# Four heads of attention in 32 rows: first and second scores of two pairs as four row tiles, maxima added by a product with ones

## The chip, the cores and the metric

The kernel runs on all 8 cores of one Trainium2 chip, each with 8 of the 64 items and the same program. The metric is the device time of the slowest core in microseconds, the median over runs.

## What is computed

Everything is fp32. Per item, x is 128 x 160 and the context 120 x 96. Two blocks follow each other; the change is in the attention of the first one, which is computed twice (over itself, then over the context):

```python
def _attn(x, ctx, wq, wk, wv, wo, bo, heads):          # heads 20, 8 wide each
    q, k, v = x @ wq, ctx @ wk, ctx @ wv               # split into heads
    sim = einsum("bhid,bhjd->bhij", q, k) * scale
    a = softmax(sim, axis=-1)
    return einsum("bhij,bhjd->bhid", a, v) @ wo + bo   # heads joined
h1 = _ln(x, n1_g, n1_b);  x = _attn(h1, h1, ...) + x   # self: 128 keys
h2 = _ln(x, n2_g, n2_b);  x = _attn(h2, context, ...) + x   # cross: 120 keys
h3 = _ln(x, n3_g, n3_b);  a, g = split(h3 @ ff_w1 + ff_b1)
x = a * gelu(g) @ ff_w2 + ff_b2 + x
# then a second block (8 heads of 20, two attention branches, output projection), left as it is
```

## The kernel before

**Items, duos, pairs.** The first attention counts 16 items (J): 8 for self, 8 for cross. Two items are a duo (8 of them), and a duo has five *pairs* (`SLOTS`), 40 in all. A pair is two groups of four heads, 1024 columns of scores. Pairs 0 to 3 of a duo are the first sixteen heads of its two items; the tail (pair 4) holds the last four heads of both.

**One pair, step by step.** `project_qk` (TensorE, L562 and L563, for the keys of cross L559) makes queries and keys of the pair in one bank, with each group of four heads at a half of 64 rows; ScalarE copies them out (L392, L393), writing ones into four spare rows of the keys by a bias. GpSimd masks the keys (`place_blocks`, L338): four copies side by side, each with the rows of one head kept. `scores1` (L592) multiplies queries by that, two row tiles of 64 rows, into `S1` (two banks). VectorE takes the negative maximum over keys (`reduce_max`, L441). `join_max` (L602, L603) adds, in a bank, the transposed queries and the transposed maxima, so that the maxima land in the four spare rows; VectorE masks the result (`place_queries`, L448). `scores2` (L613), again two row tiles of 64 rows, gives the transposed scores with the maximum already subtracted in `S2`, and ScalarE takes the exponential (L414) into `pT`. `weighted` multiplies it by the values (L629) and by ones for the sums (L634), both in four column tiles of 32, once two pairs are there; `weighted_tail` (L648) does both for the tail in one product. VectorE divides (L484, L486). `project_out` (L660, L661) closes the duo.

**Order.** It is written by hand, one queue per engine. `stages` calls `order(i, d, phase)` for stage i = 5d + phase. In stage i TensorE issues: maxima of pair i+1, first scores of i+2, second scores of i, then a weighted product in phases 0, 2 and 4, the projection of pair i+4, and one of turning h, projecting values, projecting the output. There is one `S1` and one `S2`: the next first scores wait for the reduce, the next second scores for the exponential.

**Around it.** Before stage 0, loads and the first normalisation. On GpSimd also the normalisations, the biases, and the splitting of the feed-forward's weights in stages 10 to 24 (`midway`). After the last pair come the rest of the normalisations, interleaved with the turning of h for the feed-forward (`tensor_ahead`, L902, L903), whose first product is L918. Its products are fp32r, 512 columns (L918 to L921).

Of the kernel before, what the change touches and what calls it, by code (L numbers as in the profile page):

```python
# [68 lines left out]
ATTENTION_PIECES = [("wq", 512), ("wk", 512), ("wv", D), ("wo", D), ("wo_tail0", D), ("wo_tail1", D)]  # L69
SELF_TAIL_PIECES = [("wq", 512), ("wk", 512), ("wv", D)]  # L70
CROSS_TAIL_PIECES = [("wq", 512)]
MARK_PIECES = [("mask", 4), ("ones_rows", 1), ("ones", 128)]
# [176 lines left out]
def attention(nc, ctx, M):  # L249
# [11 lines left out]
    def sem(name):  # L261
# [4 lines left out]
    mask, ones_rows, ones = (M.marks.piece(name) for name in ("mask", "ones_rows", "ones"))  # L266
# [3 lines left out]
    qT, kT = sb("qT", [128, SLOTS, N]), sb("kT", [128, SLOTS, N])  # L270
    kB, qB = sb("kB", [128, 2, 4, N]), sb("qB", [128, 2, 4, N])
    negmax = sb("negmax", [N, 2, 2, 64])
# [5 lines left out]
    qk_done, qk_ready, kB_ready, s1_done, max_ready = (  # L278
        sem(n) for n in ("qk_done", "qk_ready", "kB_ready", "s1_done", "max_ready"))
    t_done, qB_ready, s2_done, p_ready = (sem(n) for n in ("t_done", "qB_ready", "s2_done", "p_ready"))  # L280
# [5 lines left out]
    QK, QM, PV, MISC = M.ps[4:8]  # L286
# [9 lines left out]
    def pair_items(n):  # L296

        d, s = divmod(n, SLOTS)
        return (2 * d, 2 * d + 1) if s == TAIL else (2 * d + s // 2,)
# [17 lines left out]
    def zero(pool):  # L317
        pool.memset(h[:, :, D:256], 0.0).then_inc(zeroed, 1)
        pool.memset(negmax[:, :, :, :], 0.0).then_inc(zeroed, 1)
        pool.memset(aT_tail[:, :, :], 0.0).then_inc(zeroed, 1)  # L320

    def gpsimd(pool, rstd_at_start, midway):
# [9 lines left out]
        def place_blocks(n):  # L332

            pool.wait_ge(qk_ready, n + 1)
            if n >= 2:
                pool.wait_ge(s1_done, n - 1)
            nk = pair_keys(n)
            pool.tensor_tensor(kB[:, n % 2, :, 0:nk], kT[:, n % SLOTS, 0:nk].unsqueeze(1).broadcast_to([128, 4, nk]),  # L338
                               mask.unsqueeze(2).broadcast_to([128, 4, nk]), ALU.mult).then_inc(kB_ready, 1)
# [7 lines left out]
        def order(i, d, phase):  # L347
            at(place_blocks, i + 3, PAIRS)
            if phase == 0:
                at(normalise, 2 * d + 3, J)  # L350
            elif phase == 2:
                at(add_bias, 2 * d, J)
                at(add_bias, 2 * d + 1, J)
                at(reciprocal_deviation, d - 2, DUOS - 2)
            elif phase == 4:
                at(normalise, 2 * d + 4, J)
            midway(i)

# [3 lines left out]
        pool.wait_ge(zeroed, 3)  # L362
# [4 lines left out]
        normalise(1)  # L367
        pool.memset(vpad[:, :, :, :], 0.0).then_inc(zeroed, 1)
# [3 lines left out]
        stages(order, -3, PAIRS)  # L372
# [3 lines left out]
    def scalar(act, first, last):  # L376
        def copy_hT(j):
            act.wait_ge(h_turned, j + 1)
            if j >= 4:

                act.wait_ge(qk_done, SLOTS * ((j - 4) // 2) + SLOTS)
# [4 lines left out]
        def copy_qk(n):  # L386

            act.wait_ge(qk_done, n + 1)
            if n >= SLOTS:
                act.wait_ge(s2_done, n - SLOTS + 1)  # L390
            nk = pair_keys(n)
            act.activation(qT[:, n % SLOTS, :], QK[:, 0:N], ACT.Copy)  # L392
            act.activation(kT[:, n % SLOTS, 0:nk], QK[:, N:N + nk], ACT.Identity, bias=ones_rows).then_inc(qk_ready, 1)  # L393

        def copy_v(j):
            act.wait_ge(v_done, j + 1)
            if j == 0:
                act.wait_ge(zeroed, 4)
            if j >= 4:
                act.wait_ge(pv_done, 3 * ((j - 4) // 2) + 3)  # L400
# [5 lines left out]
        def exps(n):  # L406

            act.wait_ge(s2_done, n + 1)
            if n >= 4:

                d, s = divmod(n - 4, SLOTS)
                act.wait_ge(pv_done, 3 * d + s // 2 + 1)
# [3 lines left out]
        def order(i, d, phase):  # L416
            at(exps, i, PAIRS)
            at(copy_qk, i + 4, PAIRS)
            if phase == 0:
                at(copy_hT, 2 * d + 2, J)  # L420
            elif phase == 1:
                at(copy_v, 2 * d + 1, J)
            elif phase == 2:
                at(copy_hT, 2 * d + 3, J)
            elif phase == 4:
                at(copy_v, 2 * d + 2, J)

        if first < 0:
            act.wait_ge(M.marks.loaded, 16)
# [4 lines left out]
    def vector(dve, first, last):  # L434
        def reduce_max(n):
# [3 lines left out]
            nk = pair_keys(n)  # L439
            src = S1[:, :].rearrange("p (a m n) -> p a m n", a=2, m=4)[:, :, :, 0:nk]  # L440
            dve.tensor_reduce(negmax[:, n % 2, :, 32:36], src, AX.X, ALU.max, negate=True).then_inc(max_ready, 1)  # L441

        def place_queries(n):

            dve.wait_ge(t_done, n + 1)
            if n >= 2:
                dve.wait_ge(s2_done, n - 1)
            dve.tensor_tensor(qB[:, n % 2, :, :], QM[:, 0:N].unsqueeze(1).broadcast_to([128, 4, N]),  # L448
                              mask.unsqueeze(2).broadcast_to([128, 4, N]), ALU.mult).then_inc(qB_ready, 1)
# [19 lines left out]
        def divide(w):  # L469

            d, part = divmod(w, 3)
            dve.wait_ge(pv_done, w + 1)
            if part < 2:
                j, rows, sums = 2 * d + part, 128, PV[:, N:2 * N]
# [13 lines left out]
        def order(i, d, phase):  # L488
            at(place_queries, i + 1, PAIRS)
            at(reduce_max, i + 2, PAIRS)  # L490
            if phase == 0:
                at(divide, 3 * d - 1, 3 * DUOS)
            elif phase == 1:
                for step in (statistics, aggregate):
                    at(step, 2 * d - 4, J - 4)
                    at(step, 2 * d - 3, J - 4)
            elif phase == 2:
                at(divide, 3 * d, 3 * DUOS)
            elif phase == 3:
                at(residual, 2 * d - 2, J)  # L500
                at(residual, 2 * d - 1, J)
                at(normalise, 2 * d - 4, J - 4)
                at(normalise, 2 * d - 3, J - 4)
            else:
                at(divide, 3 * d + 1, 3 * DUOS)

        def renormalise(d):
# [5 lines left out]
        if first < 0:  # L513
            dve.wait_ge(zeroed, 3)
            dve.wait_ge(M.marks.loaded, 16)
        stages(order, first, last)
        if last == PAIRS:
            divide(3 * DUOS - 1)
            renormalise(DUOS - 2)
        elif last > PAIRS:  # L520
            renormalise(DUOS - 1)
# [3 lines left out]
    def misc_free(pe, d):  # L525

        pe.wait_ge(hT_ready, 2 * d + 6)

    def tensor(pe, first, last, between):
        def turn(j):  # L530
            pe.wait_ge(h_step, 2 * (j + 1))
            if j >= 2:

                pe.wait_ge(v_ready, j - 1)
            elif j == 1:
                pe.wait_ge(hT_ready, 1)
# [3 lines left out]
        def project_qk(n):  # L540

            s, items = n % SLOTS, pair_items(n)
            cross = items[0] // B
            W, T = weights[cross], tails[cross]
            if n in (0, PAIRS // 2):
# [4 lines left out]
            pe.wait_ge(hT_ready, items[-1] + 1)  # L550
            if n >= 1:
                pe.wait_ge(qk_ready, n)
            kinds = (2, 3) if s == TAIL else (s % 2,)
            ends = (0, len(items) - 1)
# [1147 lines left out]
```

## Time and profile before

| | us |
|---|---|
| median of 3 runs | 372.64 |
| lowest, highest | 372.07, 374.92 |
| time of the profiled execution | 374.03 |
| span of its slowest core (core 3) | 372.3 |
| spans of the eight cores | 367.4 to 372.3 |

The page and the trace are of core 3 in that one execution. A timeline row gives start, duration, engine, line, operation, output and input tiles, rows*columns of the weights for TensorE, partitions x elements, and the count of instructions merged into the row. [...]

### The profile page before, as it was taken

What the parts mean: (1) busy time and instruction counts of PE and PEld (TensorE: products, weight loads), DVE (VectorE), ACT (ScalarE), POOL (GpSimd) and SP (SyncE); (2) the same over time, 40 slices, a digit from 0 to 9 for tenths busy, and PEclk for the clock granted to TensorE, in tenths of its full rate; (3) what the DMA queues carried; (4) which work ended last, traced back from release to release, by engine and by line L of the source; (5) the groups of instructions that cost most, each with busy time, mean ns of one, the idle gap of its engine ahead of it and who ended that gap; (6) DMA issues with size and microseconds to landing.
All of it is one profiled execution on the core that took longest, in us unless ns stands there. A gap on an engine that the chain in (4) does not pass through costs nothing.

```text
span 372.3 us, 8660 instructions; the slowest of 8 cores (367.4 to 372.3 us)
## 1 busy us (share of the span) xinstructions
PE 340.0 (91%) x3280; PEld 249.0 (67%) x3280; DVE 200.8 (54%) x445; ACT 157.1 (42%) x515; POOL 135.7 (36%) x239
## 2 busy tenths in 40 slices
PE   0579999999999999999999844999999999999995
PEld 0447667686666666766667533787977777777774
DVE  3254555556566666565665552342336566656673
ACT  0304333233324343333433412332368777776781
POOL 4253554335546456444345155311222203320200
PEclk9999999999999999999999985899999999999997
DMA  6990000000000000000000000000000000000000
GB/s 135 261 332 20 2 4 0 8 2 2 2 0 2 4 0 3 2 4 2 2 2 0 2 3 0 0 2 0 2 1 2 2 10 11 11 10 3 11 10 19
DMA packets 3609, 8.21 MB, mean 22 GB/s; under 512 B 464, under 2 KB 2768, under 8 KB 3312
## 3 DMA queue, kind: packets, MB, share of 16 engines
q1 hardware_dynamic: 3568, 7.66, 7.3%
q8 instruction: 27, 0.44, 0.5%
q14 instruction: 14, 0.11, 0.1%
HBM read 7.00 MB, written 0.66 MB: 21 GB/s over the span
## 4 chain that ended last, share of the span: by engine, by line
PE 89%; DMA 4%; DVE 2%; POOL 1%; issue 1%; ACT 1%; SPq 1%; POOLq 0%; ACTq 0%
PE scores L592 11%; PE scores L613 9%; PE bank L562 6%; PE scores L1352 4%; PE bank L629 4%; PE scores L1349 4%; PE bank L563 4%; DMA VEC<-in_vectors 4%; PE scores L1365 4%; PE bank L634 4%; PE bank L933 3%; PE bank L1402 3%; PE bank L603 2%; PE bank L602 2%; PE bank L648 2%; PE bank L1324 2%
## 5 line engine op out<-in xcount | busy, mean ns | idle before, releaser
L414 ACT ACTIVATE pT_a<-scores 128x1024 f32<-128x1024 f32 (+1 forms) x40 | 41.0, 1025 | 79.1 <-PE scores L613 79.1
L338 POOL TENSOR_TENSOR kB_a<-kT_a,marks_sb 128x512 f32<-128x512 f32 (+1 forms) x40 | 40.5, 1012 | 91.6 <-ACT kT_a L393 91.5
L441 DVE TENSOR_REDUCE negmax_a<-scores 128x8 f32<-128x1024 f32 (+1 forms) x40 | 47.6, 1190 | 12.1 <-PE scores L592 11.9
L592 PE MATMUL scores<-kB_a,qT_a 64*128 64x512 f32 (+1 forms) x160 | 45.3, 644 | 3.7 <-POOL kB_a L338 3.7
L1137 ACT ACTIVATE pT_a<-scores,negmax_l 128x116 f32<-128x116 f32 (+1 forms) x128 | 44.7, 355 | 7.7 <-DVE negmax_l L1203 6.6
L1203 DVE TENSOR_REDUCE negmax_l<-scores 96x2 f32<-96x256 f32 (+1 forms) x64 | 26.2, 410 | 28.4 <-PE scores L1349 15.4
L448 DVE TENSOR_TENSOR qB_a<-bank,marks_sb 128x512 f32<-128x512 f32 x40 | 27.6, 690 | 25.7 <-PE bank L603 25.7
L613 PE MATMUL scores<-qB_a,kT_a 64*128 64x512 f32 (+1 forms) x160 | 41.2, 591 | 0.0
L484 DVE RECIPROCAL rec_a<-bank 128x128 f32<-128x128 f32 (+1 forms) x24 | 23.0, 958 | 31.0 <-PE bank L634 24.8
L392 ACT ACTIVATE qT_a<-bank 128x128 f32<-128x128 f32 x40 | 11.1, 276 | 53.1 <-PE bank L563 33.1
L613 PEld LDWEIGHTS scores<-qB_a,kT_a 64*128 64x128 f32 (+1 forms) x160 | 15.0, 183 | 17.3 <-issue 17.1
L562 PE MATMUL bank<-hT_a,self_pack_sb 128*128 128x128 f32 x96 | 22.2, 316 | 3.5 <-ACT hT_a L383 2.8
L1137 ACT ACTIVATION_READ_ACCUMULATOR pT_a<-scores,negmax_l 128x1 f32 (+1 forms) x128 | 25.0, 196 | 0.0
L562 PEld LDWEIGHTS bank<-hT_a,self_pack_sb 128*128 128x128 f32 x96 | 15.8, 207 | 13.5 <-issue 13.5
L1084 POOL COPY xpad_l<-X 128x160 f32<-128x160 f32 x8 | 2.6, 320 | 53.2 <-PE bank L1402 53.2
L629 PEld LDWEIGHTS bank<-pT_a,vpad_a 128*32 128x32 f32 (+1 forms) x512 | 13.0, 109 | 12.2 <-issue 12.2
L1349 PE MATMUL scores<-qk_l,caq_l 128*96 128x256 f32 x64 | 19.9, 398 | 0.7 <-ACT pT_a L1137 0.7
L563 PE MATMUL bank<-hT_a,self_tail_sb 128*128 128x128 f32 x96 | 20.0, 293 | 0.0
L1097 POOL TENSOR_TENSOR kB_l<-keys_l,quad 128x928 f32<-128x928 f32 x8 | 13.9, 1733 | 16.4 <-ACT keys_l L1118 16.4
L1352 PE MATMUL scores<-kB_l,qk_l 128*128 128x116 f32 x128 | 19.4, 283 | 0.3 <-ACT pT_a L1137 0.3
L873 DVE SCALAR_TENSOR_TENSOR f_f<-scores,ff_pack_sb,gate_f 128x512 f32<-128x512 f32 x10 | 7.5, 751 | 21.5 <-ACT gate_f L863 21.5
L1352 PEld LDWEIGHTS scores<-kB_l,qk_l 128*128 128x128 f32 x128 | 16.7, 191 | 2.9 <-issue 1.4
(169 smaller groups left out, 738.5 us busy)
## 6 DMA issues: line engine op xcount, KB each, us to landing
ff_pack_sb<-in_ff_pack SPq DMA_DIRECT2D x1, 1685.0 KB, 19.1
last_pack_sb<-in_last_pack SPq DMA_DIRECT2D x1, 1360.0 KB, 21.2
self_pack_sb<-in_self_pack SPq DMA_DIRECT2D x1, 832.0 KB, 9.0
cross_pack_sb<-in_cross_pack SPq DMA_DIRECT2D x1, 832.0 KB, 15.5
VEC<-in_vectors SPq DMA_DIRECT2D x1, 640.0 KB, 14.1
out<-yt_l SPq DMA_DIRECT2D x8, 80.0 KB, 1.6
X<-in_x SPq DMA_DIRECT2D x1, 480.0 KB, 12.2
ctxT<-in_ctxT SPq DMA_DIRECT2D x1, 360.0 KB, 14.8
```

The lines of the kernel that those rows point to most:

```text
L338: pool.tensor_tensor(kB[:, n % 2, :, 0:nk], kT[:, n % SLOTS, 0:nk].unsqueeze(1).broadcast_to([128, 4, nk]), mask.unsqueeze(2).broadcast_to ...
L414: act.activation(pT[0:nk, n % 4, :], S2[0:nk, :], ACT.Exp, scale=scale).then_inc(p_ready, 1)
L441: dve.tensor_reduce(negmax[:, n % 2, :, 32:36], src, AX.X, ALU.max, negate=True).then_inc(max_ready, 1)
L448: dve.tensor_tensor(qB[:, n % 2, :, :], QM[:, 0:N].unsqueeze(1).broadcast_to([128, 4, N]), mask.unsqueeze(2).broadcast_to([128, 4, N]), AL ...
L562: pe.matmul(out, W.piece(which)[:, cols], hT[:, j % 4, 0, :], start=(e == ends[0]), stop=False)
L563: last = pe.matmul(out, T.piece(which)[:, cols], hT[:, j % 4, 1, :], start=False, stop=(e == ends[1]))
L592: last = pe.matmul(S1[:, 512 * a:512 * a + 512].rearrange("p (m n) -> p m n", m=4)[:, :, 0:nk], qT[rows, n % SLOTS, :], kB[rows, n % 2, :, ...
L613: last = pe.matmul(S2[0:nk, 512 * a:512 * a + 512], kT[rows, n % SLOTS, 0:nk], qB[rows, n % 2, :, :].rearrange("p m n -> p (m n)"), start= ...
L629: pe.matmul(PV[32 * c:32 * c + 32, 0:N], vpad[0:nk, u, 4 * c + m, :], pT[0:nk, slot, at:at + N], start=(m == 0), stop=(m == 3), skip_group ...
L1137: last = act.activation(p[0:rows, u, c, at:at + cols], S[c % 2][0:rows, at:at + cols], ACT.Exp, bias=negmax[0:rows, m:m + 1], accum_out=su ...
L1349: last = pe.matmul(bank[0:C, 0:256], caq[:, j, r, :], qk[:, u, :], start=True, stop=True)
L1352: last = pe.matmul(bank[:, 128 * s:128 * s + NE], qk[:, u, T2 * s:T2 * s + N], kB[:, u, r, NE * s:NE * s + NE], start=True, stop=True)
```

## The change

The four spare rows go. A group of four heads now fills just 32 rows, so a projection leaves four groups (sixteen heads) in 128 rows, and even and odd pairs lie in different halves.

- `project` makes queries and keys of sixteen heads of an item at once, three times a duo instead of five; the last four heads of both items go through `project_tails`, as products of 32 columns in four column tiles. GpSimd masks both keys and queries, three copies each a duo (`place_keys`, `place_queries`).
- `scores(n1, n2)` issues the first scores of pair i+3 and the second scores of pair i, alternating, as four row tiles of 32 rows (i and i+3 lie in different halves). The maxima are no longer in the contraction: two more row tiles in fp32r multiply ones by `maxB` and accumulate onto `S2`.
- `join_max` becomes `turn_max`, one transpose, and VectorE masks only the maxima (`place_max`, 64 partitions, written as fp32r).
- `weighted` is split into `values` and `sums`, in phases 2, 3 (first item) and 4, 0 (second item); the tail moves to phase 1.
- One stage more of lookahead (the pipeline starts at stage -6), and another order at the end: all turns for the feed-forward and their low parts come ahead of `renormalise`. The weights are packed without padding (the `self_pack` from 1664 to 960 columns).

The core of the diff:

```diff
-ATTENTION_PIECES = [("wq", 512), ("wk", 512), ("wv", D), ("wo", D), ("wo_tail0", D), ("wo_tail1", D)]
+ATTENTION_PIECES = [("wq", D), ("wk", D), ("wv", D), ("wo", D), ("wo_tail0", D), ("wo_tail1", D)]
...
+        def project_tails(d, cross, W, T):
+
+            r, nk = rows_of(SLOTS * d + TAIL), keys(2 * d)
+            quads = [(which, e, (64 - r if which == "wk" else r) + 32 * e) for which in ("wq", "wk") for e in range(2)]
+            for part in range(2):
+                for which, e, q in quads:
+                    u = (2 * d + e) % 4
+                    out = QK[q:q + 32, 2 * N:2 * N + (nk if which == "wk" else N)]
...
-        def scores1(n):
...
-        def join_max(n):
...
-        def scores2(n):
...
+        def scores(n1, n2):
...
+            if one:
+                pe.wait_ge(kB_ready, unit_of(n1) + 1)
+                if n1 >= 1:
+                    pe.wait_ge(max_ready, n1)
+            if two:
+                pe.wait_ge(qB_ready, unit_of(n2) + 1)
+                pe.wait_ge(maxB_ready, n2 + 1)
+                if n2 == 0:
+                    pe.wait_ge(zeroed, 5)
+                else:
+                    pe.wait_ge(p_ready, n2)
             for a in range(2):
+                if one:
+                    (own, blocks, _), nk, r = operands(n1), pair_keys(n1), rows_of(n1) + 32 * a
+                    first = pe.matmul(S1[:, 512 * a:512 * a + 512].rearrange("p (m n) -> p m n", m=4)[:, :, 0:nk],
+                                      own[r:r + 32, 0, :], blocks[r:r + 32, :, 0:nk], start=True, stop=True,
+                                      tile_position=(r, 0))
+                    if a == 1:
+                        first.then_inc(s1_done, 1)
+                if two:
+                    (own, _, blocks), nk, r = operands(n2), pair_keys(n2), rows_of(n2) + 32 * a
+                    pe.matmul(S2[0:nk, 512 * a:512 * a + 512], own[r:r + 32, 1, 0:nk],
+                              blocks[r:r + 32, :, :].rearrange("p m n -> p (m n)"), start=True, stop=False,
+                              tile_position=(r, 0))
+            if two:
+                for a in range(2):
+                    nk, r = pair_keys(n2), rows_of(n2) + 32 * a
+                    last = pe.matmul(S2[0:nk, 512 * a:512 * a + 512], all_ones[r:r + 32, 0:nk],
+                                     maxB[r:r + 32, :, :].rearrange("p m n -> p (m n)"), start=False, stop=True,
+                                     tile_position=(r, 0))
+                last.then_inc(s2_done, 1)
+
+        def turn_max(n):
 
             pe.wait_ge(max_ready, n + 1)
             if n >= 1:
+                pe.wait_ge(maxB_ready, n)
+            pe.transpose(MT[:, 0:N], negmax[:, n % 2, :], M.ident[:, :]).then_inc(t_done, 1)
...
         def order(i, d, phase):
+            if phase == 1:
+                at(turn, 2 * d + 3, J)
             elif phase == 3:
+                at(project_v, 2 * d + 1, J)
+            scores(i + 3, i)
+            if phase == 0:
+                at(sums, 2 * d - 1, J)
+            elif phase == 1:
+                at(values_tail, d - 1, DUOS)
+            elif phase == 2:
+                at(values, 2 * d, J)
+            elif phase == 3:
+                at(sums, 2 * d, J)
+            else:
+                at(values, 2 * d + 1, J)
+                at(project, 3 * d + 5, 3 * DUOS)
+            at(turn_max, i + 2, PAIRS)
+            if phase == 0:
+                at(project, 3 * d + 3, 3 * DUOS)
+            elif phase == 1:
+                at(project_v, 2 * d, J)
+            elif phase == 2:
+                at(project, 3 * d + 4, 3 * DUOS)
+            elif phase == 3:
                 at(project_out, d - 1, DUOS)
+            else:
+                at(turn, 2 * d + 4, J)
...
-            attn.vector(dve, -2, 37)
+            attn.vector(dve, -3, PAIRS)
             ffn.vector_ahead(dve, 0, 1)
-            attn.vector(dve, 37, 38)
+            attn.vector(dve, PAIRS, PAIRS + 1)
             ffn.vector_ahead(dve, 1, 2)
...
+            attn.vector(dve, PAIRS + 1, PAIRS + 2)
+            ffn.vector_ahead(dve, 2, ffn.Q)
+            attn.renormalise(dve, DUOS - 2)
+            attn.vector(dve, PAIRS + 2, PAIRS + 5)
+            attn.renormalise(dve, DUOS - 1)
```

On VectorE a stage now issues: in phase 4 the residuals, the reduce of pair i+3, a division in phases 0, 1 and 3, the masked maxima of pair i+2, then normalisation (phase 1) or statistics (phase 4).

## Rows read from the trace of the kernel before

**Rows 1.** The page: TensorE busy in the span, and its granted clock.

```profile
PE 340.0 (91%) x3280; PEld 249.0 (67%) x3280; DVE 200.8 (54%) x445; ACT 157.1 (42%) x515; POOL 135.7 (36%) x239
...
PEclk9999999999999999999999985899999999999997
```

**Rows 2.** The page: the chain that ended last, by engine.

```profile
PE 89%; DMA 4%; DVE 2%; POOL 1%; issue 1%; ACT 1%; SPq 1%; POOLq 0%; ACTq 0%
```

**Rows 3.** Stretches: length, busy us (instructions) of PE, PEld, DVE, ACT, POOL, clock, DMA.

```profile
74.50:100.05 25.55, 25.55 (x293) 18.20 (x291) 14.82 (x25) 8.97 (x19) 12.57 (x22) 1.00 0.01 2
138.70:162.10 23.40, 23.40 (x278) 16.25 (x280) 14.60 (x25) 8.49 (x19) 12.15 (x22) 1.00 0.01 2
209.30:225.00 15.70, 10.48 (x190) 7.82 (x189) 7.50 (x20) 3.96 (x7) 6.44 (x16) 0.88 0.01 2
```

**Rows 4.** Timeline of TensorE in one self duo: start, duration, line.

```profile
74.49 1.08 PE L629 MATMUL bank<-pT_a,vpad_a 128*32 128x128 f32 x32
...
75.39 1.06 PE L634 MATMUL bank<-pT_a,marks_sb 128*32 128x128 f32 x32
...
76.38 0.49 PE L562 MATMUL bank<-hT_a,self_pack_sb 128*128 128x128 f32 x2
...
77.37 0.44 PE L581 MATMUL bank<-self_pack_sb,hT_a 128*128 128x160 f32 x2
...
77.92 0.38 PE L602 MATMUL bank<-qT_a,ident 128*128 128x128 f32 x2
...
78.45 1.13 PE L592 MATMUL scores<-kB_a,qT_a 64*128 64x512 f32 x4
...
79.42 1.02 PE L613 MATMUL scores<-qB_a,kT_a 64*128 64x512 f32 x4
...
80.37 0.30 PE L648 MATMUL bank<-pT_a,vpad_a 128*32 128x128 f32 x2
...
81.38 0.49 PE L562 MATMUL bank<-hT_a,self_pack_sb 128*128 128x128 f32 x2
...
83.27 0.27 PE L537 MATMUL bank<-ident,h_a 128*128 128x128 f32 x1
...
83.49 0.39 PE L602 MATMUL bank<-qT_a,ident 128*128 128x128 f32 x2
...
96.49 0.44 PE L660 MATMUL bank<-self_pack_sb,aT_a 128*128 128x160 f32 x2
...
97.58 0.38 PE L602 MATMUL bank<-qT_a,ident 128*128 128x128 f32 x2
```

**Rows 5.** Timeline of TensorE in the feed-forward, fp32r products.

```profile
242.37 0.39 PE L920 MATMUL scores<-hT_f,w_low_f 128*128 128x512 f32 x1
242.60 0.40 PE L921 MATMUL scores<-hsT_f,w1s_f 128*128 128x512 f32 x1
```

**Rows 6.** Timeline of VectorE in the same self duo.

```profile
76.51 0.96 DVE L484 RECIPROCAL rec_a<-bank 128x128 f32<-128x128 f32 x1 [1.54 <-PE bank L634]
...
78.56 0.69 DVE L448 TENSOR_TENSOR qB_a<-bank,marks_sb 128x512 f32<-128x512 f32 x1 [0.77 <-PE bank L603]
...
79.63 1.23 DVE L441 TENSOR_REDUCE negmax_a<-scores 128x8 f32<-128x1024 f32 x1 [0.38 <-PE scores L592]
```

**Rows 7.** Timelines of ScalarE and GpSimd in the same self duo.

```profile
74.61 1.02 ACT L414 ACTIVATE pT_a<-scores 128x1024 f32<-128x1024 f32 x1 [2.92 <-PE scores L613]
...
84.08 1.04 POOL L338 TENSOR_TENSOR kB_a<-kT_a,marks_sb 128x512 f32<-128x512 f32 x1 [1.93 <-ACT kT_a L393]
```

**Rows 8.** TensorE at stage 0, and the page: the load of the self pack.

```profile
29.46 1.13 PE L592 MATMUL scores<-kB_a,qT_a 64*128 64x512 f32 x4
...
self_pack_sb<-in_self_pack SPq DMA_DIRECT2D x1, 832.0 KB, 9.0
```

**Rows 9.** TensorE: last second scores; first product of the third feed-forward tile.

```profile
214.28 1.12 PE L613 MATMUL scores<-qB_a,kT_a 64*120 64x512 f32 x4
...
237.59 0.48 PE L918 MATMUL scores<-hT_f,w_high_f 128*128 128x512 f32 x1
```

More of the change, by code:

```diff
@@ L371, in gpsimd @@
         pool.wait_ge(M.vectors_loaded, 16)
[L372 removed]
+        stages(order, -SLOTS, PAIRS)
     def scalar(act, first, last):
@@ L469, in divide @@
         def divide(w):
[L471 to L474, printed above, removed]
+            d, e = divmod(w, 3)
+            dve.wait_ge(pv_done, 5 * d + min(2 * e + 2, 5))
+            if e < 2:
+                j, rows, sums = 2 * d + e, 128, PV[:, N:2 * N]
                 if j >= 4:
@@ L549, in project_qk @@
                 pe.wait_ge(M.ctx_loaded, 16)
[L550 to L554, printed above, removed]
-            for which, out in (("wq", QK[:, 0:N]), ("wk", QK[:, N:N + pair_keys(n)])):
-                for e, (j, kind) in enumerate(zip(items, kinds)):
-                    cols = slice(128 * kind, 128 * kind + 128)
+            pe.wait_ge(hT_ready, 2 * d + min(e + 1, 2))
@@ new lines, in project @@
+            if w >= 1:
+                pe.wait_ge(qk_ready, w)
+            if e == 2:
+                project_tails(d, cross, W, T)
+                return
+            j, nk = 2 * d + e, keys(2 * d)
+            for which, out in (("wq", QK[:, 0:N]), ("wk", QK[:, N:N + nk])):
+                if cross and which == "wk":
+                    last = pe.matmul(out, W.piece("wk", C)[:, 0:128], M.ctxT[:, j % B, :], start=True, stop=True)
+                    continue
+                pe.matmul(out, W.piece(which)[:, 0:128], hT[:, j % 4, 0, :], start=True, stop=False)
+                last = pe.matmul(out, T.piece(which)[:, 0:128], hT[:, j % 4, 1, :], start=False, stop=True)
@@ L558, in project_qk @@
+            last.then_inc(qk_done, 1)
+        def project_tails(d, cross, W, T):
[5 more added lines that the diff above has]
+                    out = QK[q:q + 32, 2 * N:2 * N + (nk if which == "wk" else N)]
                     if cross and which == "wk":
-                        last = pe.matmul(out, W.piece("wk", C)[:, cols], M.ctxT[:, j % B, :], start=(e == ends[0]),
-                                         stop=(e == ends[1]))
+                        if part == 0:
+                            last = pe.matmul(out, W.piece("wk", C)[:, 128:160], M.ctxT[:, (2 * d + e) % B, :], start=True,
+                                             stop=True, skip_group_check=True)
@@ L561, in project_qk @@
                         continue
-                    pe.matmul(out, W.piece(which)[:, cols], hT[:, j % 4, 0, :], start=(e == ends[0]), stop=False)
-                    last = pe.matmul(out, T.piece(which)[:, cols], hT[:, j % 4, 1, :], start=False, stop=(e == ends[1]))
+                    last = pe.matmul(out, (W, T)[part].piece(which)[:, 128:160], hT[:, u, part, :], start=(part == 0),
+                                     stop=(part == 1), skip_group_check=True)
             last.then_inc(qk_done, 1)
```

377 lines of the change are left out of this document (186 added, 191 removed).

## The prediction

> **What bounds the kernel now.** I read the page first, then the chain of work that ended last, the table of stretches, and last the timeline of each engine over one duo of the first attention. On the page [rows 1] the reader is to see TensorE busy for 340.0 of 372.3 us at a granted clock of nine to ten tenths. The chain [rows 2] says the same in another way: 89% of it is TensorE, so what shortens TensorE's queue shortens the kernel until another engine takes over. The stretches [rows 3] show where the change can act: a duo (five pairs) of self attention takes 25.55 us with TensorE busy for all of it, one of cross attention 23.40 us, likewise full. In the same stretches VectorE works 14.82 and 14.60 us, ScalarE 8.97 and 8.49, GpSimd 12.57 and 12.15. So up to the end of the eighth duo the time is a plain sum over TensorE's queue, and the others have at least 8.8 us of slack a duo. The third stretch, the way into the feed-forward, is different: 15.70 us with TensorE busy for 10.48, so there latency counts.
>
> **The old duo as a sum.** Widths are differences of starts in [rows 4]: values 0.90 and sums 0.99, projection of a pair 0.99, projection of values 0.55, adding the maxima 0.53, first scores 0.97, second scores 0.95, the tail's product 1.01, projection of the tail pair 1.89, the turning of h 0.22, output projection 1.09. With their counts: 2x1.89 + 4x0.99 + 1.89 + 2x0.55 + 5x0.53 + 5x1.92 + 1.01 + 2x0.22 + 1.09 = 25.52, against 25.55 read. The sum closes, so I may reprice its terms.
>
> Three prices come out of it. A matmul with 128 moving columns costs (1.89 - 0.99)/4 = 0.225 us. Going from one shape of tile to another costs about 0.09 on leaving and 0.09 on entering (0.99 - 4x0.225; 0.53 - 2x0.225; sums 0.99 against values 0.90). And tiles side by side are free: values is 16 matmuls of four column tiles in 0.90 us, 0.056 each, a quarter of 0.225; first scores is two row tiles of 512 columns in 0.97, where one alone would be about 4x0.225 = 0.90. Of the 0.97 and 0.95 some 0.1 each is entering and leaving, so a run of two streams for 0.86.
>
> **The change, part by part (self duo).**
> 1. Scores. Two runs of two row tiles (1.92 a pair) become one run of four. No row shows four row tiles at once. Bounds: fully side by side 0.86 of streaming plus 0.1 for entering and 0.1 for leaving, 1.06; two by two, 0.97 + 0.95 = 1.92. I take 1.06, because two row tiles cost what one does, four column tiles do as well, and the four tiles here write four different banks. The products with ones are new: two row tiles, 512 columns, fp32r. An fp32r matmul of 512 columns has 0.23 between starts [rows 5]; side by side that is 0.23 for both, one behind the other 0.46. I take 0.23. A pair then costs 1.29 in place of 1.92; five: 6.45.
> 2. Adding the maxima (two matmuls, 0.53) becomes one transpose, 0.11 by the turning of h (0.22 for two), with 0.09 for entering: 0.20, five: 1.00. Leaving full tiles ahead of each run of scores stays: 5x0.08 = 0.40.
> 3. Projections: 24 full matmuls (4x0.99 + 1.89 = 5.85) become 8 full, 1.80, and 8 of 32 columns in four column tiles, 2x0.225 = 0.45.
> 4. Values and sums are split over two phases, so each pays its leaving: 4x0.99 = 3.96. The tail 1.01, value projection 1.10, turning 0.44 and output 1.09 stay.
> Sum: 6.45 + 1.00 + 0.40 + 1.80 + 0.45 + 3.96 + 1.01 + 1.10 + 0.44 + 1.09 = 17.70. That saves 7.85 a duo.
> Cross duo: the keys need one matmul and the values one instead of two, so 2x0.225 and 2x0.27 less: 16.70, saving 6.70.
>
> The four row tiles can be weighed by a rule. First the row: two tiles of 512 columns take 0.97, 0.48 each [rows 4]. The Trainium skill, "TensorE: Matmul & The Clock Gate", section "Part 3: Packing small matmuls — row/col tiling", states 3.07x as measured for four row tiles of 512 columns, not 4x. By that the run would stream for 4x0.90/3.07 = 1.17 instead of 0.86, an estimate from that page, and the kernel would end near 328. No run here shows it yet.
>
> **Does another engine take over?** VectorE keeps its list: five reduces of 1.23, five masked copies of 0.69 (half the partitions, same columns), three divisions of 0.96 and a multiply [rows 6], with the residual work about 14.8 us against 17.70, and 14.6 against 16.70. First scores go three pairs ahead, so the reduce has until the next run of scores: it begins 1.18 us after the run's start (78.45 to 79.63), ends at 2.45, and the shortest stage is 1.29 + 0.99 + 0.20 and a projection, about 3.2. Laying the phases against each other, VectorE is late by some 0.5 us in the stage with the tail's division and the second normalisation, and catches up in the next one, which has no division. Its margin is small but there. Exp, 1.02 [rows 7], begins about 1.4 into a stage and ends at 2.5. GpSimd gets six masked copies instead of five, 1.04 each [rows 7]: 13.6 in 17.70; each is due a stage or more after its projection. ScalarE copies less.
>
> **Ends.** Stage 0 of the pipeline began at 29.46 [rows 8]. The first stages run on GpSimd and loads; the pack ahead of the remaining vectors shrinks from 832 KB [rows 8] to 480 KB, but one copy more stands in GpSimd's queue: I count 0.8 gained (from 0 to 2). The first duo lacks the sums of a duo before it: 1.0 more. In the last duo, stages 35 to 38 give 4.0, about 0.6 of a cross duo. From the last second scores (214.28) to the third tile of the feed-forward (237.59) is 23.3 us [rows 9]. Now three items' turns and the low parts come ahead of the second normalisation. The first two feed-forward tiles start sooner, but gating still waits for both last normalisations on VectorE, which follow output projection, residual, statistics and two items' work on GpSimd. Laid out with durations of [rows 6, 7] this comes to 20, so 3 gained (from 0 to 5).
>
> **The sum.** 4x7.85 + 3x6.70 = 51.5; with 4.0, 1.0, 0.8 and 3 it is 60.3. Against it: a switch between fp32 and fp32r, and waits that leave some 0.1 us at each of 38 runs, 3.8. Net 56.5. The profiled execution took 374.03 and spans 372.3; that gives 317.5 for it, and 316 against the median of 372.64.
>
> **Rivals.**
> - *VectorE becomes the bound.* Its pause of 0.38 ahead of each reduce [rows 6] cannot be hidden if nothing is queued behind, nor its wait for the turned maxima. 14.82 + 5x0.38 + 5x0.5 = 19.2 for a self duo, 19.0 for a cross one: 1.5x4 + 2.3x3.6 = 14 more, 330. For it: 84 to 87% busy. Against: three pairs of lookahead, and the turn no longer waits for the reduce of its own stage.
> - *The four tiles slow each other.* If a third of the way from 0.86 to 1.72 is lost, a run costs 0.29 more, 38 runs 11 us: 327. For it: nothing in the rows; against it: neither two row tiles nor four column tiles show such a loss. The 3.07x of the Trainium skill's page "TensorE: Matmul & The Clock Gate" is of this kind.
> - *Row tiles run two by two.* Each run 0.86 longer, 37 runs: 32 more, 348. For it: no row shows more than two row tiles. Against: four column tiles do overlap.
> - *Slower: the four tiles do not overlap*, the alternation between two banks' products putting each behind the other. Then a run is 4x0.90 + 0.46 and the switches 0.2, 4.26 instead of 1.29: 3.0x38 = 113 more, 429. It decides from a run of 1.29 + 56.5/38 = 2.8 us on. Only an utter lack of overlap gives it; two tiles of this shape already overlap.
> - *The clock falls* because TensorE now pauses. It was 1.00 in all full duos and 0.88 in the stretch with gaps of its own [rows 3]. Work at half clock costs itself once more; of some 130 us of attention, 56 would have to run low for no gain at all. The 0.88 came with 5.2 us idle in 15.7; a full duo is expected to idle under 1 in 17.7.
>
> **How the numbers follow.** My forecast (309 to 323 by its own bounds: no waits at all and 2 more at the ends, or the run of four 0.15 dearer) has 0.70. VectorE as the bound, 324 to 336: 0.10. Four tiles slowing each other, 324 to 332: 0.06. Two by two, or two troubles together, 337 to 355: 0.08. No change within 1%: 0.02. Slower, by serial tiles or a clock that stays low: 0.04. The range 309 to 336 holds about 0.85. About 1% is what a measurement of this kernel tells from no change; faster by more than that 0.94, within 0.02, slower 0.04.
>
> **What would show it.** Runs of scores, ones included, some 1.2 us from start to next start, the four first records within 0.03 us; 3.4 to 3.6 us a stage; a self duo of 17.7 to 18.3 us and a cross duo of 16.7 to 17.3 with TensorE over 95% busy at clock 1.00; VectorE busy 14.8 in each; the products with ones 0.23 apart from what follows; third feed-forward tile 20 us after the last second scores. Runs of 1.9 would mean two by two. TensorE idle ahead of the scores with the reduce or the maxima's copy as releaser would mean VectorE. What would make it wrong most: the run of four, which is a third of the gain.

## The result and the profile after

| | before | after |
|---|---|---|
| median of 4 runs, same chip (us) | 373.43 | 318.87 |
| profiled execution (us) | 374.03 | 317.51 |
| span of its slowest core (us) | 372.3 (core 3) | 315.7 (core 4) |
| spans of the eight cores (us) | 367.4 to 372.3 | 312.1 to 315.7 |

The ratio is 0.853 (95% interval 0.847 to 0.858): 54.6 us less by the medians, 56.5 by the profiled executions, which is the difference that the sum was made for. One of after's four executions, at 342.92 us with the granted clock at 0.89 to 0.91 on cores 0 to 3, is in the median from which the differences below are taken (318.55 without it), and not in the ratio.

The page of after, against [rows 1, 2, 8]:

```profile
PE 285.3 (90%) x3128; PEld 202.3 (64%) x3128; DVE 200.4 (63%) x445; ACT 148.4 (47%) x467; POOL 143.9 (46%) x249
...
PEclk9999999999999999999999899999999999999997
...
PE 84%; DVE 4%; DMA 4%; POOL 3%; issue 2%; ACT 1%; SPq 1%; POOLq 0%; DVEq 0%; ACTq 0%
...
self_pack_sb<-in_self_pack SPq DMA_DIRECT2D x1, 480.0 KB, 7.3
```

TensorE lost 54.7 us of busy time and is still the engine of the chain. VectorE has the same busy time as before in a shorter span, and its share of the chain went from 2 to 4%.

Stretches of after, columns as in [rows 3]: a self duo, two cross duos, the way from the last second scores to the third feed-forward tile, and the rest:

```profile
62.72:80.48 17.76, 17.76 (x269) 11.93 (x268) 15.51 (x24) 7.69 (x13) 12.03 (x21) 1.00 0.02 4
114.96:131.64 16.68, 16.68 (x259) 10.82 (x255) 14.47 (x26) 7.57 (x13) 12.39 (x21) 1.00 0.01 2
131.64:148.57 16.93, 16.93 (x260) 10.85 (x256) 14.60 (x25) 7.58 (x13) 10.02 (x16) 1.00 0.01 2
162.50:181.36 18.86, 12.96 (x140) 9.48 (x139) 8.39 (x28) 6.00 (x15) 10.79 (x26) 0.91 0.01 1
181.36:315.70 134.34, 129.03 (x1014) 101.39 (x1013) 72.09 (x221) 80.91 (x348) 26.61 (x42) 0.99 0.02 6
```

A self duo went from 25.55 to 17.76 us, a cross duo from 23.40 to 16.7 to 16.9, with TensorE busy for every microsecond of these three. The steps along the slowest core's span:

| | before | after | saved |
|---|---|---|---|
| start of the span to stage 0 | 29.46 | 31.23 | -1.8 |
| stage 0 to last second scores | 184.82 | 131.27 | 53.5 |
| last second scores to third feed-forward tile | 23.31 | 18.86 | 4.5 |
| from there to the end | 134.7 | 134.34 | 0.4 |

TensorE's timeline of after, one stage of a self duo (against [rows 4]):

```profile
64.64 0.69 PE L668 MATMUL scores<-kB_a,qk_a 32*128 32x512 f32 x1
64.65 0.69 PE L675 MATMUL scores<-qB_a,qk_a 32*128 32x512 f32 x1
64.65 0.69 PE L668 MATMUL scores<-kB_a,qk_a 32*128 32x512 f32 x1
64.66 0.69 PE L675 MATMUL scores<-qB_a,qk_a 32*128 32x512 f32 x1
65.17 0.59 PE L668 MATMUL scores<-kB_a,qk_a 32*128 32x512 f32 x1
...
65.21 0.80 PE L681 MATMUL scores<-maxB_a,all_ones_a 32*128 32x512 f32 x2
65.94 1.08 PE L720 MATMUL bank<-pT_a,marks_sb 128*32 128x128 f32 x32
66.95 0.33 PE L691 MATMUL bank<-ident,negmax_a 128*128 128x128 f32 x1
```

An fp32 matmul leaves two records in these timelines, so the four row tiles leave four at 64.6 and four more at 65.2; the products with ones, in fp32r, leave one each. Durations of neighbours overlap, so a cost is read between starts. The four first records start within 0.02 us of each other: four row tiles, two with one pair's keys and two with another pair's queries, stream side by side. The whole run with the ones takes 65.94 - 64.64 = 1.30 us, the sums 1.01, the turn 0.16.

### The profile page after: what moved, and what is told of

Read it like the earlier page. It is cut to its first block, busy times and chain, and to the rows that moved or that the text cites. A ratio compares the mean times of both kernels' runs of the same rounds, so it can differ in the third digit from the quotient of the medians.

```text
span 315.7 us, 8286 instructions; the slowest of 8 cores (312.1 to 315.7 us)
## 1 busy us (share of the span) xinstructions
PE 285.3 (90%) x3128; PEld 202.3 (64%) x3128; DVE 200.4 (63%) x445; ACT 148.4 (47%) x467; POOL 143.9 (46%) x249
## 4 chain that ended last, share of the span: by engine, by line
PE 84%; DVE 4%; DMA 4%; POOL 3%; issue 2%; ACT 1%; SPq 1%; POOLq 0%; DVEq 0%; ACTq 0%
PE scores L668 14%; PE scores L1449 5%; PE bank L720 5%; PE bank L710 5%; PE scores L1446 5%; PE scores L1462 4%; DMA X<-in_x 4%; PE bank L1030 3%; PE bank L1499 3%; PE bank L691 3%; PE scores L681 3%; PE bank L734 2%; PE bank L1421 2%; PE bank L616 2%; PE bank L617 2%
## 5 line engine op out<-in xcount | busy, mean ns | idle before, releaser
L668 PE MATMUL scores<-kB_a,qk_a 32*128 32x512 f32 (+1 forms) x128 | 38.9, 682 | 8.7 <-POOL kB_a L355 6.6
L675 PE MATMUL scores<-qB_a,qk_a 32*128 32x512 f32 (+1 forms) x128 | 36.8, 648 | 0.0
L681 PE MATMUL scores<-maxB_a,all_ones_a 32*128 32x512 f32 (+1 forms) x80 | 32.2, 792 | 0.0
L503 DVE TENSOR_TENSOR maxB_a<-bank,marks_sb 64x512 fp32r<-64x512 f32 x40 | 27.4, 685 | 5.8 <-PE bank L691 5.3
L355 POOL TENSOR_TENSOR kB_a<-qk_a,marks_sb 128x512 f32<-128x512 f32 (+1 forms) x16 | 16.2, 1012 | 25.7 <-ACT qk_a L435 25.7
L1446 PE MATMUL scores<-qk_l,caq_l 128*96 128x256 f32 x64 | 19.9, 398 | 0.7 <-ACT pT_a L1234 0.7
L668 PEld LDWEIGHTS scores<-kB_a,qk_a 32*128 32x128 f32 x128 | 10.7, 198 | 14.8 <-issue 7.6
L1449 PEld LDWEIGHTS scores<-kB_l,qk_l 128*128 128x128 f32 x128 | 16.7, 191 | 2.9 <-issue 1.4
L720 PEld LDWEIGHTS bank<-pT_a,marks_sb 128*32 128x32 f32 (+1 forms) x512 | 13.0, 109 | 8.6 <-issue 8.6
L1462 PE MATMUL scores<-ident,pT_a 128*116 128x128 f32 (+1 forms) x128 | 18.4, 267 | 0.0
L435 ACT ACTIVATE qk_a<-bank 128x256 f32<-128x256 f32 x16 | 6.1, 383 | 25.6 <-PE bank L617 18.2
```

Of the source, the lines that this page charges most:

```text
L503: dve.tensor_tensor(maxB[rows, :, :], MT[rows, 0:N].unsqueeze(1).broadcast_to(shape), max_mask[rows, :].unsqueeze(2).broadcast_to(shape), ...
L668: first = pe.matmul(S1[:, 512 * a:512 * a + 512].rearrange("p (m n) -> p m n", m=4)[:, :, 0:nk], own[r:r + 32, 0, :], blocks[r:r + 32, :, ...
L675: pe.matmul(S2[0:nk, 512 * a:512 * a + 512], own[r:r + 32, 1, 0:nk], blocks[r:r + 32, :, :].rearrange("p m n -> p (m n)"), start=True, sto ...
L681: last = pe.matmul(S2[0:nk, 512 * a:512 * a + 512], all_ones[r:r + 32, 0:nk], maxB[r:r + 32, :, :].rearrange("p m n -> p (m n)"), start=Fa ...
L720: last = pe.matmul(PV[32 * c:32 * c + 32, N:2 * N], ones[0:nk, m, :], pT[0:nk, slot, at:at + N], start=False, stop=(m == 3), skip_group_ch ...
L1446: last = pe.matmul(bank[0:C, 0:256], caq[:, j, r, :], qk[:, u, :], start=True, stop=True)
```

## The experiments

All are edits of the kernel after. Ratios are to the kernel before, run beside each on the same chip (its median was 373.4 to 374.0 everywhere); after itself is 0.853. Differences in us are between medians, or, where that is said, between the spans of the slowest cores.

### Two runs instead of one

```diff
-            scores(i + 3, i)
+            scores(i + 3, -1)
+            at(turn_max, i + 2, PAIRS)
+            scores(-1, i)
```

(and no `turn_max` later in the stage)

> The changed kernel with the scores again in two runs of two row tiles: first scores of pair i+3, then turning the maxima, then second scores of pair i with the products with ones. Theory (four row tiles cost what two do, TensorE sets the pace): the second run streams for its own 0.86 us and has its own entering and leaving of 0.2, so 1.0 more at each of some 37 stages, 38 us, about 357 us; a self duo of 22.8 instead of 17.8. Rival (the gain comes from the projections and the rest, four tiles give little): under 10 us more. Rival (VectorE already close to the bound hides part of it): 25 to 30 us more.

Measured: 386.91 us in the profiled execution against 373.97, the median of before: slower than the old kernel, and 69 us above after. It ran twice (the other time 411.37), the figures here are of that one execution, and there is no interval; but all its cores, at 376.0 to 385.1, lie above before's. In duos at full clock the loss is near what was expected, with some waiting on top: 24.2 to 24.3 us for a self duo against 17.76, 23.4 for a cross duo against 16.7, so 1.3 a stage. The waiting comes from the edit too, which turns the maxima ahead of the second scores. One stage with such a wait:

```profile
96.21 1.13 PE L668 MATMUL scores<-kB_a,qk_a 32*128 32x512 f32 x4
97.75 0.30 PE L691 MATMUL bank<-ident,negmax_a 128*128 128x128 f32 x1 [0.42 <-DVE maxB_a L503]
97.99 1.13 PE L675 MATMUL scores<-qB_a,qk_a 32*128 32x512 f32 x4
98.55 0.80 PE L681 MATMUL scores<-maxB_a,all_ones_a 32*128 32x512 f32 x2
99.28 0.97 PE L710 MATMUL bank<-pT_a,vpad_a 128*32 128x128 f32 x28
```

At 1.3 a stage, 38 stages are 49 of the 69 us. Of the rest most is the clock. At the start the second scores and the ones kept the durations of the half clock for 15 us more (TensorE's timeline of core 2, the slowest; six others rose at 50 to 55 us as well, core 7 at 39):

```profile
30.93 2.08 PE L675 MATMUL scores<-qB_a,qk_a 32*128 32x512 f32 x4
...
44.43 2.08 PE L675 MATMUL scores<-qB_a,qk_a 32*128 32x512 f32 x4
45.51 1.42 PE L681 MATMUL scores<-maxB_a,all_ones_a 32*128 32x512 f32 x2
...
53.22 1.13 PE L675 MATMUL scores<-qB_a,qk_a 32*128 32x512 f32 x4
```

And it fell again in the last duo, on all eight cores. On core 2 it fell between two waits of TensorE for the masked maxima, the second scores taking 1.12 us after the first wait and 2.06 after the second:

```profile
210.63 0.30 PE L691 MATMUL bank<-ident,negmax_a 128*128 128x128 f32 x1 [1.22 <-DVE maxB_a L503]
210.86 1.12 PE L675 MATMUL scores<-qB_a,qk_a 32*120 32x512 f32 x4
...
215.87 0.45 PE L691 MATMUL bank<-ident,negmax_a 128*128 128x128 f32 x1 [1.25 <-DVE maxB_a L503]
216.25 2.06 PE L675 MATMUL scores<-qB_a,qk_a 32*120 32x512 f32 x4
```

Stretches of the same core (the clock is the third number from the right; the 1.00 of the first one is not to be trusted, its records are the long ones above):

```profile
30.00:50.00 20.00, 20.00 (x83) 9.88 (x82) 5.73 (x6) 4.14 (x6) 3.55 (x4) 1.00 0.00 1
...
210.00:220.00 10.00, 8.12 (x76) 4.51 (x80) 4.72 (x8) 2.35 (x3) 2.10 (x6) 0.62 0.01 2
220.00:230.00 10.00, 10.00 (x66) 5.72 (x58) 1.80 (x4) 1.33 (x2) 0.00 (x0) 0.50 0.00 1
```

TensorE was busy without a gap from 30 to 50 and from 220 to 230 us, and the slow clock stayed; where it fell, from 210 to 220, TensorE had paused. So the four-tile run is what makes the change pay: without it the rest is slower than before. And a part of its gain, some 20 us by this difference (the two waits of the last duo among them), goes with a clock that is held in after. This part rests on one execution.

### The order of the four tiles

The loop over `a` is split in two, so that both first scores stand ahead of both second scores.

> The changed kernel with the four row tiles in another order: both tiles of the first scores, then both of the second scores, in one run. Theory (tiles in different rows overlap whatever their order): within 1 us, the four first records still within 0.03 us. Rival (only the alternation of two score banks lets four overlap): two by two, 0.86 at each of 37 stages, 30 us more.

Measured: 318.03 us, 0.850 (0.845 to 0.854). The alternation in the code costs or brings nothing; the four tiles overlap in either order.

### The maxima are not added

The two products with ones are left out, and the second scores close the accumulation themselves. The exponential is taken of scores from which no maximum was subtracted.

> The changed kernel without the products with ones: the maxima are no longer added to the second scores, everything else stays, the masked maxima too. Theory (TensorE sets the pace and each product pair costs 0.23): 0.23 x 40 = 9 us less, about 310; a self duo of 16.6. Rival (VectorE, busy 15.5 of 17.8 us in a self duo, takes over at once): 3 us less or nothing, with pauses of TensorE ahead of the scores that wait for the reduce.

Measured: 311.23 us, 0.831 (0.827 to 0.836), 7.6 less. A self duo takes 16.55 us instead of 17.76. A run of four takes 65.09 - 64.03 = 1.06 us:

```profile
64.03 0.69 PE L675 MATMUL scores<-qB_a,qk_a 32*128 32x512 f32 x1
...
64.58 0.59 PE L675 MATMUL scores<-qB_a,qk_a 32*128 32x512 f32 x1
65.09 1.08 PE L715 MATMUL bank<-pT_a,marks_sb 128*32 128x128 f32 x32
```

1.30 - 1.06 = 0.24 for two row tiles in fp32r, where one such product has 0.23 between starts: side by side, and no price for changing the type that could be seen.

### The ones in fp32

`maxB` and `all_ones` are fp32, so each of the products leaves two records.

> The changed kernel with the products with ones in fp32 instead of fp32r (maxima and ones stored as fp32). Theory (an fp32 run of two row tiles of 512 columns streams for 0.86 us where the fp32r one takes 0.23, and TensorE sets the pace): 0.63 at each of 40 stages, 25 us more, about 344, with self duos of 20.9. Rival (the first record's latency hides in the run): 15 us or less.

Measured: 343.14 us, 0.918 (0.914 to 0.923), 24.3 more. The run takes 61.38 - 59.46 = 1.92 us, 0.62 more than with fp32r; 40 of them make 24.8. Here a microsecond of TensorE is a microsecond of the kernel.

### The projections twice

The loop of `project` over `wq` and `wk` runs twice, into the same places.

> The changed kernel with the projections of the first sixteen heads issued twice (the second overwrites the first with the same values): 8 more full matmuls a self duo, 6 a cross duo. Theory (TensorE sets the pace, each costs 0.225): 1.8 x 4 + 1.35 x 4 = 12.6 us more, all of it, about 331; so the 3.6 us a self duo that the change took off the projections is worth 3.6. Rival (VectorE shares the bound): 8 us or less.

Measured: 328.91 us, 0.880 (0.875 to 0.885): 10.0 more by the medians, 12.5 by the spans (328.2 against 315.7). From stage 0 to the last second scores it is 11.2 more; 12.6 was expected. A self duo takes 19.49 us and a cross duo 18.0, so 1.7 and 1.3 more for eight and six matmuls, 0.22 each where the prediction has 0.225. What the projections shed in the change was worth its price.

### More work on VectorE

A memset of 0.48 us stands in every stage of VectorE.

> The changed kernel with one more instruction on VectorE in each stage, a memset of 128 x 512 that nobody reads (about 0.48 us), after the masked maxima. It adds 2.4 us to VectorE's 15.5 in a self duo, to 17.9, just above TensorE's 17.8; 19 us in all. Theory (TensorE sets the pace, VectorE has about 2 us of slack a duo; a 15.2 us cross duo with less work on TensorE shows where VectorE binds, 0.6 above its own busy time): the duos lengthen to about 18.5 and 17.7, 3 to 9 us more. Rival (VectorE is the bound in effect already): 15 us or more.

Measured: 324.85 us, 0.869 (0.866 to 0.872): 6.0 more, 0.15 a stage for 0.48 of work. Two thirds of it fit into the gaps. In 110 to 145 us of core 0 TensorE is busy for 33.27 of 35 us and VectorE for 32.69 (in after 35.00 and 30.38), so TensorE has begun to wait.

### Less work on TensorE

As without the maxima, and the values' product runs over one of four parts (the output is partial).

> The changed kernel without the products with ones and with one of four products in the values (the output's values are therefore partial): another 0.65 us less for each of 16 items on TensorE, 1.3 a duo, so that TensorE would need some 15.3 us of a self duo, less than VectorE's 15.5. Theory (VectorE is the next bound and it stops the gain): a self duo of 16 to 16.5 us, some 13 us less than the changed kernel in all instead of the 19.7 of TensorE's own sum. Rival (VectorE's waits are so well hidden that TensorE still sets the pace): 19 us less.

Measured: 308.3 us, 0.826 (0.822 to 0.830): 10.6 less than after, 2.9 less than without the maxima. The second step took some 10 us from TensorE by the expectation's own 0.65 for each of 16 items, and gave 2.9. A stretch of it:

```profile
110.00:145.00 35.00, 32.73 (x440) 18.99 (x439) 32.84 (x56) 16.33 (x28) 25.36 (x41) 1.00 0.01 2
```

VectorE is busy for 94%, and a cross duo takes 15.0 to 15.6 us, where the cross duos of after have 14.5 to 14.6 us of VectorE in them. The next bound stands 1.1 to 1.7 us below the cross duo of the changed kernel.

### The start: TensorE warmed, then filled

```diff
+            if i == -3:
+                for _ in range(5):
+                    pe.matmul(S2[:, 0:512], M.ident[:, :], M.self_w.sb[:, 0:512], start=True, stop=True)
             scores(i + 3, i)
```

> The changed kernel with five matmuls of 128 x 512 (fp32, identity by weights, into a bank that is not yet in use) issued ahead of the first scores, where TensorE stands idle from 13.3 to 19.9 us. Theory (the start lost 1.8 us against the kernel before because three runs of first scores at half clock, 2.08 each, now precede stage 0): the clock is up when the first scores run, they take about 1.1, stage 0 starts at 27 to 28 instead of 31.2, 3 to 4 us less in all. Rival (the start hangs on GpSimd's masked keys and the reduce of 1.23, not on TensorE's clock): under 1 us.

Measured: 316.81 us, 0.849 (0.845 to 0.853), where 3 to 4 us less than after were expected; this interval overlaps after's. The first scores now run at 1.13 instead of 2.08 and stage 0 begins 7.7 to 9.8 us after them instead of 11.4. But the added matmuls keep TensorE, so the first scores begin later, at 18.8 us as a mean of the eight cores against 17.4, and stage 0 comes 1.5 us earlier. And the clock falls again, on all eight cores; on core 0, the slowest, at stage 0:

```profile
19.46 1.13 PE L668 MATMUL scores<-kB_a,qk_a 32*128 32x512 f32 x4
...
27.14 1.19 PE L668 MATMUL scores<-kB_a,qk_a 32*128 32x512 f32 x1 [0.22 <-issue]
```

```profile
22.00:27.00 5.00, 3.66 (x28) 1.48 (x28) 3.00 (x3) 0.64 (x4) 4.04 (x6) 0.96 0.40 150
27.00:33.00 6.00, 5.86 (x25) 3.61 (x29) 2.64 (x4) 2.17 (x4) 1.77 (x2) 0.50 0.00 0
```

The next kernel also fills the two empty row tiles of the first scores' runs ahead of stage 0 with products into `S2` that nothing reads.

> The kernel of the warm start, and in the three stages before stage 0 the two row tiles that stand empty are filled with products that nobody reads (into the idle second scores). In the warm start the clock fell to half again at 27.1 us, after three runs that filled half of the rows, and stayed there until 33. Theory (the fall came from what ran, half-filled runs, since TensorE at half clock stayed there through 20 us of uninterrupted work in the kernel with two runs of two tiles): the clock stays at 2.4 GHz level from stage -3 on, stage 3 (fourth run of four tiles) starts some 2.5 to 3.5 us earlier than in the warm start, about 314. Rival (the pauses of 0.4 and 1.2 us made it fall): it falls as before, no gain.

Measured: 315.31 us, 0.845 (0.840 to 0.850), an interval that still overlaps after's. On seven cores the clock stays at 1.00; core 7 alone falls. Core 0, then core 7:

```profile
27.00:33.00 6.00, 5.21 (x39) 3.02 (x39) 4.50 (x6) 3.71 (x8) 3.25 (x4) 1.00 0.03 8
```

```profile
22.00:27.00 5.00, 3.87 (x29) 1.41 (x32) 2.31 (x3) 0.00 (x0) 3.19 (x6) 0.74 0.49 198
```

Four cores of the kernel before this one waited 0.44 and 1.15 us for the reduce and fell; five here waited 0.42 and 1.13 and held. So with like waits the added products held the clock. But the waits may count too:

```profile
22.64 0.70 PE L670 MATMUL scores<-kB_a,qk_a 32*128 32x512 f32 x2 [0.71 <-DVE negmax_a L495]
```

```profile
21.85 0.70 PE L670 MATMUL scores<-kB_a,qk_a 32*128 32x512 f32 x2 [1.19 <-DVE negmax_a L495]
```

The first row is core 0, the second core 7. Of the sixteen cores in the profiled executions of this kernel and of the combined one below, three fell, and these are the three whose first wait for the reduce was 1.19 us; in the other thirteen it was 0.42 to 0.84. That is read from the traces; no run sets this wait by itself.

### The end: an earlier deviation

GpSimd's `deviations(7)` goes ahead of its fifth item for the feed-forward.

> The changed kernel with one step moved on GpSimd: the last pair of deviations comes after item 4 of the feed-forward's normalisation instead of after item 5. Theory (the third feed-forward tile waits for VectorE's gating, which stands behind the last normalisation, which waits for these deviations behind 2.2 us of item 5): 2 us less, third tile about 17 us after the last second scores instead of 18.9. Rival (another wait, such as item 5's turning, takes its place): nothing.

Measured: 318.09 us, 0.852 (0.847 to 0.856). In the trace the way from the last second scores to the third tile is 17.4 us instead of 18.9, against 17 expected; the median can't tell this from nothing. The cores can: from the last second scores but one to the end of the span it is 156.5 to 156.8 us on the eight cores of after, and 154.8 to 155.8 here.

### Together

> The full start and the early deviation together. Theory (both are on the path that sets the end, at its two ends): their gains add, 1 us below the full start; if the full start works about 313, otherwise about 316. Rival (one of the gains was scatter between chips): no difference to the full start.

Measured: 312.42 us, 0.836 (0.833 to 0.840), the best kernel here: 16% below before, clear of after, and below the start's edits alone (0.845, 0.840 to 0.850), which ran on the same chip. That is 2.9 us for the deviation, where 1 was expected. The same distance to the end is 156.8 to 158.1 us with the start's edits alone and 154.8 to 155.3 here, so the start's edits alone had lost up to 1.3 us at the end; why is not shown.

## Why the prediction held, and where it did not

The forecast was 316 us; 318.87 was measured. Of the saving, 56.5 was forecast for the profiled execution and its span gives 56.6. That they agree to 0.1 is luck: one term had the wrong sign, several others were off by 0.8 to 2.4 us, and the errors cancelled.

- **TensorE's queue as the sum: shown.** The self duo was forecast at 17.70 and is 17.76, the cross duo at 16.70 and is 16.68 and 16.93. For the stretch from stage 0 to the last second scores the sum says 51.5 + 4.0 + 1.0 less 3.8, 52.7; it is 53.5. Part of this is luck: TensorE is idle for 1.4 us of this stretch (129.87 busy of 131.27), so the 3.8 for waits was too much, and it covered other terms. From second scores to second scores the fourth duo, already partly cross, went from 24.21 to 17.24 and saved 6.97 where 7.85 was counted, the fifth from 23.38 to 17.45, 5.93 for 6.70, and the rest of the last 14.98 to 12.22, 2.8 for 4.0.
- **Four row tiles as cheap as two: shown.** 1.06 without the ones was forecast and measured, and 1.30 with them against 1.29. It was chosen from two bounds, 1.06 and 1.92, by the rows of two row tiles and four column tiles. Four row tiles of fp32 took what two took, 0.86 of streaming. The 3.07x for four row tiles that the Trainium skill's page "TensorE: Matmul & The Clock Gate" states in "Part 3: Packing small matmuls — row/col tiling" would give 1.17, an estimate from that page; the trace does not agree with it.
- **Ones side by side in fp32r: shown** (0.24 against 0.23, and 0.62 dearer in fp32).
- **Projections, tail, turning of maxima:** shown for the projections alone, by doubling them (11.2 us in the attention). For the rest the closed sums of the duos speak; none was tried by itself.
- **VectorE nearly the bound: shown, its size off.** 14.8 was forecast for a self duo and 15.51 is there. The difference is one row: the second normalisation takes 1.36 instead of 0.63. A self duo, then the first cross duo with TensorE's row in it:

```profile
70.77 0.96 DVE L539 RECIPROCAL rec_a<-bank 64x128 f32<-64x128 f32 x1
...
72.81 1.36 DVE L129 TENSOR_SCALAR XH<-X,MV,rstd 128x160 f32<-128x160 f32 x2
74.20 1.23 DVE L495 TENSOR_REDUCE negmax_a<-scores 128x8 f32<-128x1024 f32 x1
...
76.71 1.23 DVE L495 TENSOR_REDUCE negmax_a<-scores 128x8 f32<-128x1024 f32 x1 [0.69 <-PE scores L668]
```

```profile
107.57 1.36 DVE L129 TENSOR_SCALAR XH<-X,MV,rstd 128x160 f32<-128x160 f32 x2
108.96 1.16 DVE L495 TENSOR_REDUCE negmax_a<-scores 128x8 f32<-128x960 f32 x1
110.22 0.64 PE L668 MATMUL scores<-kB_a,qk_a 32*128 32x480 f32 x1 [0.72 <-issue]
```

  In the self duo the reduce starts right behind the normalisation, late; in the next stage it waits for the scores again. That it is late once a duo and catches up was forecast. In the first cross duo it is so late that TensorE stands for 0.72: the next first scores begin 0.10 after the end of this reduce, for which they have to wait by the code (the profile names no releaser). This is half of TensorE's idle time in the attention.
- **The start: the step that failed.** "I count 0.8 gained (from 0 to 2)": the slowest core lost 1.8. The count looked at loads and GpSimd alone, and there it was right: the first scores begin at 19.87 us on the slowest core against 21.18 (17.4 against 18.6 as a mean of eight). It left out TensorE's own work of the lead-in. From there to stage 0 it was 8.3 us (7.1 to 8.3 on the eight cores) and is 11.4, on every core of after alike. One stage more of lookahead puts three runs of first scores ahead of stage 0 instead of two, each at half clock and the next one waiting for its reduce. The row of before, then those of after:

```profile
26.05 1.41 PE L592 MATMUL scores<-kB_a,qT_a 64*128 64x512 f32 x4
```

```profile
19.87 2.08 PE L668 MATMUL scores<-kB_a,qk_a 32*128 32x512 f32 x4 [6.58 <-POOL kB_a L355]
...
23.88 2.08 PE L668 MATMUL scores<-kB_a,qk_a 32*128 32x512 f32 x4
...
27.38 2.08 PE L668 MATMUL scores<-kB_a,qk_a 32*128 32x512 f32 x4 [1.01 <-DVE negmax_a L495]
...
31.23 1.22 PE L668 MATMUL scores<-kB_a,qk_a 32*128 32x512 f32 x1
```

  The page's clock row shows nine tenths in these slices, so read the records: 2.08 is the half clock, 1.13 the full one. In before the clock had risen by the second run, which took 1.41 here and 1.13 on six of the eight cores; in after it had not risen by the third. The two kernels with an edited start confirm it in their traces: both bring the lead-in to 7.7 to 9.8 us, and where the clock held throughout, three runs took 7.8 to 8.2, about as long as before's two. So it is the clock more than the added stage that cost. By the medians the filled one stands at 0.845 against after's 0.853, some 3 us, but the intervals overlap.
- **The end: right in direction, too small.** 3 gained was forecast (20 us), 4.5 came (18.86). Its last wait is still GpSimd's, for the statistics and the item:

```profile
179.55 0.64 DVE L129 TENSOR_SCALAR XH<-X,MV,rstd 128x160 f32<-128x160 f32 x2 [4.29 <-POOL rstd L120]
...
181.19 0.30 PE L999 MATMUL bank<-ident,h_f 128*128 128x128 f32 x1 [2.51 <-POOL h_f L233]
```

- **The rivals.** Tiles that slow each other (a run of 1.58), two by two (1.29 + 0.86 = 2.15 with the ones; the sign of 1.9 that I gave left them out) and serial tiles (4.3) are out by the 1.30. VectorE as the bound is out by TensorE's full duos, but it takes over once TensorE has 0.3 us a stage less to do (the kernel with less work on TensorE). The rival of the clock was given TensorE's pauses as its condition. In after's duos it did not come, and a pause of 0.72 at 109.5 left the clock at 1.00. In the kernel with two runs the clock fell where TensorE paused, so the condition may hold for the fall; but at its start it stayed low through 20 us without a pause, so pauses are not the whole of it.

Left open is what of TensorE's work holds the clock. Runs of two row tiles of 32 rows stood in the stretches of the attention that fell or stayed low (except the three cores with the filled start), but the kernel with two runs also had full clock in the middle duos, where products of four column tiles over all rows stand between them.

## What to carry to other kernels

Where one engine is full, price its queue by distances between starts, one price for each shape and one for each change of shape; where TensorE did not wait it gave the full duos to 0.1 to 0.2 us. A sum that agrees can still hold errors that cancel, so compare it term by term. Small products that fill different rows of TensorE can share one run even if they belong to different pairs and banks, in any order; here the kernel with such runs also kept its clock where the one without them did not. Then look at the lead-in and the next engine: a deeper pipeline adds its own stages at the start, at whatever clock is granted there, and the busy time of the second engine sets how far the next gain can go.

## What was unexpected of the hardware

- TensorE stayed at half clock for 20 us of unbroken work (30 to 50 us of the kernel with two runs), and in its last duo, once it had fallen between two pauses of 1.2 us to 0.50, it stayed there through 10 us at 100% busy.
- VectorE's pair of `TENSOR_SCALAR` over 128x160 took 1.36 us at 72.81 and 107.57 and 0.84 at 90.11, where GpSimd ran a masked copy of 512 columns or a product of 160 beside it, and 0.62 and 0.64 at 124.79 and 141.70, where GpSimd stood idle; before it took 0.63 in each of eight places. The coincidence is read from the timelines; it was not tried by itself.
- The first scores begin at 15.7 to 19.9 us on the eight cores of one execution of after, and the core where they come last is the slowest of the eight, as in before (17.2 to 21.2, core 3). A gain in the start counts only if it reaches that core.
